# Down projection with high and low weight parts as one 512-column operand, and the feed-forward slots dealt anew

**Profile.** How to read it: one execution, slowest core, us unless ns; L and a number is a source line. 1 busy time by engine, 2 the same in 40 slices (tenths; PEclk the granted TensorE clock), 3 DMA queues, 4 the chain that set the end, 5 groups by cost and what they waited for, 6 DMA issues and landing times.

```text
span 178.1 us, 3579 instructions
## 1 busy us (share of the span) xinstructions
PE 165.8 (93%) x1316; PEld 154.5 (87%) x1317; DVE 132.6 (74%) x436; ACT 72.6 (41%) x133; POOL 83.7 (47%) x88
## 2 busy tenths in 40 slices
PE   7959478999999999999999999999999999999992
PEld 2434138999999999998999999998999999999991
DVE  0699987899977998999779997999487733333343
ACT  3499603854445353321342633302544143222240
POOL 2599829799399422540434214602543023333320
PEclk9995799999999999999999999999999999999998
DMA  4999742540000000400000003100000013000001
GB/s 141 297 404 305 230 123 70 169 88 4 0 0 4 6 0 0 90 3 0 4 0 2 4 0 48 40 4 0 0 4 2 0 20 72 2 4 0 0 0 59
DMA packets 4881, 9.77 MB, mean 55 GB/s; under 512 B 480, under 2 KB 3120, under 8 KB 4864
## 3 DMA queue, kind: packets, MB, share of 16 engines
q1 hardware_dynamic: 4816, 9.47, 18.1%
q0 software_dynamic: 48, 0.08, 0.1%
HBM read 7.98 MB, written 1.05 MB: 51 GB/s over the span
## 4 chain that ended last, share of the span: by engine, by line
PE 70%; DVE 25%; issue 2%; ACT 1%; POOL 1%; DVEq 0%; POOLq 0%
PE gate L348 22%; PE down L386 21%; PE up L348 19%; DVE work L594 9%; DVE top L590 8%; PE gate L395 2%; DVE xs L731 1%; DVE h L708 1%; DVE h L699 1%; PE misc L302 1%; PE misc L318 1%; PE misc L316 1%; PE misc L294 1%; ACT silu_sb L501 1%; PE up L277 1%
## 5 line engine op out<-in xcount | busy, mean ns | idle before, releaser
L810 POOL TENSOR_TENSOR h_lo<-h,h_hi 128x512 fp32r<-128x512 f32 x32 | 41.4, 1294 | 77.3 <-ACT h_hi L512 77.3
L512 ACT ACTIVATE h_hi<-h 128x512 fp32r<-128x512 f32 (+1 forms) x36 | 21.9, 608 | 48.4 <-DVE h L708 39.7
L348 PE MATMUL gate<-yT_hi,w_hi 128*128 128x256 f32 x136 | 36.0, 288 | 1.2 <-DVE h L708 0.6
L348 PE MATMUL gate<-yT_hi,w_lo 128*128 128x256 f32 x136 | 34.5, 278 | 0.0
L699 DVE TENSOR_TENSOR h<-gate,c_sb 128x512 f32<-128x512 f32 (+1 forms) x24 | 15.4, 642 | 22.9 <-ACT gate L499 20.9
L348 PE MATMUL up<-yT_hi,w_hi 128*128 128x256 f32 x128 | 32.3, 277 | 0.0
L348 PE MATMUL up<-yT_hi,w_lo 128*128 128x256 f32 x128 | 32.3, 277 | 0.0
L386 PE MATMUL down<-w_hi,h_hi 128*128 128x256 f32 x128 | 31.9, 283 | 0.0
L386 PE MATMUL down<-w_lo,h_hi 128*128 128x256 f32 x128 | 31.7, 281 | 0.0
L805 POOL TENSOR_TENSOR w_lo<-raw,w_hi 128x1024 fp32r<-128x1024 f32 (+1 forms) x13 | 29.8, 2301 | 1.0 <-DVE y L628 0.9
L348 PEld LDWEIGHTS gate<-yT_hi,w_hi 128*128 128x128 f32 x136 | 25.6, 188 | 2.1 <-issue 2.0
(11 more groups left out here) (126 smaller groups left out, 249.7 us busy)
## 6 DMA issues: line engine op xcount, KB each, us to landing
raw<-wpack SPq DMA_DIRECT2D x12, 512.0 KB, 4.4
xs<-x SPq DMA_DIRECT2D x4, 256.0 KB, 6.9
out<-xs SPq DMA_DIRECT2D x8, 128.0 KB, 2.1
c_sb<-cT SPq DMA_DIRECT2D x4, 128.0 KB
raw<-wpack SPq DMA_DIRECT2D x1, 256.0 KB, 2.6
qk_sb<-qk_in SPq DMA_DIRECT2D x1, 192.0 KB, 5.5
qk_sb<-qk_in SPq DMA_DIRECT2D x1, 96.0 KB, 2.5
const_sb<-const POOLq DMA_DIRECT2D x1, 80.0 KB, 3.6
```

What stands on the lines that cost most here:

```text
L348: last = pe.matmul(dst[s % 2][:, q * NTOK:(q + 1) * NTOK], w[:, wk], y_part[:, g, k * NTOK:(k + 1) * NTOK], start=(y_part is yT_hi and k = ...
L512: act.activation(h_hi[rows, s % 3, 0:cols], h32[rows, s % 2, 0:cols], ACT.Copy).then_inc(hhi_done, 1)
L810: pool.tensor_tensor(h_lo[:, s % 3, :], h32[:, s % 2, :], h_hi[:, s % 3, :].bitcast(F32), ALU.subtract).then_inc(hlo_done, 1)
```

**Old kernel.**

- time, median of 3: 179.61 us (179.55 to 180.31)
- profiled execution: 179.87 us, span 178.1 us
- TensorE matmul busy: 165.8 us, 93%
- VectorE busy: 132.6 us, 74%
- ScalarE, GpSimd busy: 72.6 us, 41%; 83.7 us, 47%
- mean granted TensorE clock: 0.977
- chain that ended last: PE 70%, DVE 25%

**Computes.**

```python
# adjacency of ctx, the 76 largest of 256 per row kept
thr = top_k(sim, 76)[0][:, :, -1:]
A = sigmoid(sim) * (sim >= thr); A = (A + A.swapaxes(-1, -2)) * 0.5
x = x + tanh(g_xattn) * ((1 - gamma) * layernorm(x) + gamma * A)
# feed-forward on t = layernorm(x)
moe = sum_e combine[:, e] * (silu(t @ wg[e]) * (t @ wu[e])) @ wd[e]      # 8 experts x 176
sh = (silu(t @ swg) * (t @ swu)) @ swd                                   # 704
x = x + tanh(g_ffn) * (moe + sh * sigmoid(t @ shared_gate))
```

**Change tried.** The high and low weights lie in one tile, so that the down projection can take both as one moving operand of 512 columns: the product by the high weights lands in the left half of a bank, that by the low ones in the right half. Each bank now holds one row half, first the shared sums, then the expert sums. Slot 2 now holds the last shared chunk and the tail (18 matmuls in gate_up, 10 in down), slots 3 to 7 two expert chunks each, slot 8 the last expert chunk (12 and 6). The side-by-side form is used in slots 3 to 7 (3 to 5 in the last batch). The shared sums are added to xs between slots 2 and 3, the right halves in one addition after the last side-by-side slot, the left halves at the end. The slot of an operation of VectorE is told in its loop at the end of the diff.

```diff
-C_SLOT = SH_CH // 2
-C_SLOTS = PAIRS - C_SLOT
+C_SLOT = SH_CH // 2 + 1
+C_SLOTS = SLOTS - C_SLOT
...
+def chunks_of(m):
+    if m < SH_CH // 2:
+        return 2 * m, 2 * m + 1
+    if m < C_SLOT:
+        return SH_CH - 1, CHUNKS
+    return tuple(c for c in (2 * m - 1, 2 * m) if c < CHUNKS)
...
+def side_by_side_low(g, m):
+    return C_SLOT <= m < (SLOTS - 3 if g == NB - 1 else SLOTS - 1)
...
-        down_ps = [bank("down0"), bank("down1")]
+        down_both = ctx.enter_context(nc.psum_tensor("down", [P, 2, 512], F32))
+        down_ps = [down_both[:, r, :] for r in range(2)]
...
-        w_hi = sb("w_hi", [P, WCOLS], F32R)
-        w_lo = sb("w_lo", [P, WCOLS], F32R)
+        w_both = sb("w_both", [P, 2, WCOLS], F32R)
+        w_hi, w_lo = w_both[:, 0, :], w_both[:, 1, :]
...
             def down(s):
...
-                if m == C_SLOT and g >= 1:
-                    pe.wait_ge(moe_added, g)
-                chunks = (2 * m, 2 * m + 1)
+                if m == C_SLOT:
+                    pe.wait_ge(shared_added, 2 * (g + 1))
+                if m > C_SLOT and side_by_side_low(g, m - 1) and not side_by_side_low(g, m):
+                    pe.wait_ge(low_added, g + 1)
+                chunks = chunks_of(m)
...
+                def high_times_both(q, r):
+                    at = wd_at(chunks[q])[1]
+                    first = m in (0, C_SLOT) and q == 0
+                    if side_by_side_low(g, m):
+                        pe.matmul(down_ps[r][:, :], h_hi[:, s % 3, rows(q, r)], w_both[:, :, at:at + D],
+                                  start=first, stop=False, skip_group_check=True)
+                        return None
+                    pe.matmul(down_ps[r][:, 0:D], h_hi[:, s % 3, rows(q, r)], w_hi[:, at:at + D],
+                              start=first, stop=False, skip_group_check=True)
+                    return pe.matmul(down_ps[r][:, 0:D], h_hi[:, s % 3, rows(q, r)], w_lo[:, at:at + D],
+                                     start=False, stop=chunks[q] == CHUNKS, skip_group_check=True)
...
+                if m == SLOTS - 1:
+                    high_times_both(0, 0)
                     low_made(pe, s)
+                    low_times_high(0, 0).then_inc(first_rows_done, 1)
+                    high_times_both(0, 1)
+                    low_times_high(0, 1).then_inc(down_done, 1)
                     return
...
-            def add_moe(b):
-                xb = xs[:, 2 * b:2 * b + 2, :]
-                dve.wait_ge(down_done, SLOTS * b + PAIRS)
-                dve.scalar_tensor_tensor(xb, down_ps[0][:, :].rearrange("p (r n) -> p r n", r=2), c_ffn, xb,
-                                         ALU.mult, ALU.add).then_inc(moe_added, 1)
+            def add_shared(b):
+                dve.wait_ge(shared_done, b + 1)
+                dve.wait_ge(down_done, SLOTS * b + C_SLOT)
+                for r in range(2):
+                    xr = xs[:, 2 * b + r, :]
+                    dve.scalar_tensor_tensor(xr, down_ps[r][:, 0:D], shared_w[:, b, r:r + 1], xr,
+                                             ALU.mult, ALU.add).then_inc(shared_added, 1)
+            def add_low(b):
+                xb = xs[:, 2 * b:2 * b + 2, :]
+                last = max(m for m in range(SLOTS) if side_by_side_low(b, m))
+                dve.wait_ge(shared_added, 2 * (b + 1))
+                dve.wait_ge(down_done, SLOTS * b + last + 1)
+                dve.scalar_tensor_tensor(xb, down_both[:, :, D:2 * D], c_ffn, xb, ALU.mult, ALU.add).then_inc(low_added, 1)
+            def add_experts(b):
+                dve.wait_ge(low_added, b + 1)
                 for r in range(2):
                     xr = xs[:, 2 * b + r, :]
-                    dve.scalar_tensor_tensor(xr, down_ps[1][:, r * D:(r + 1) * D], shared_w[:, b, r:r + 1], xr,
-                                             ALU.mult, ALU.add).then_inc(out_done, 1)
+                    dve.wait_ge(*((first_rows_done, b + 1) if r == 0 else (down_done, SLOTS * (b + 1))))
+                    dve.scalar_tensor_tensor(xr, down_ps[r][:, 0:D], c_ffn, xr, ALU.mult, ALU.add).then_inc(out_done, 1)
...
                 if m == 0:
                     if b < NB:
                         topk_rounds(b, 0, 1)
-                    if g >= 1:
-                        tail_lo(g - 1)
                     route_first(g)
                     route_second(g)
...
                 hidden(s)
                 if m == 0 and g >= 1:
-                    add_moe(g - 1)
+                    add_low(g - 1)
                 if m == 1 and g >= 1:
-                    add_shared(g - 1)
+                    add_experts(g - 1)
+                if m == 4:
+                    add_shared(g)
                 if m <= 2 and b < NB:
                     topk_rounds(b, *TOPK_DONE[m:m + 2])
+                if m == 2:
+                    tail_lo(g)
                 if m == 5 and b < NB:
                     adjacency(b)
-            tail_lo(NB - 1)
-            add_moe(NB - 1)
-            add_shared(NB - 1)
+                if m == 7 and b == NB:
+                    add_low(g)
+            add_experts(NB - 1)
```

More of the change, by code:

```diff
@@ L41 @@
 TAIL = E * EI + SI - CHUNKS * P
-PAIRS = CHUNKS // 2
-SLOTS = PAIRS + 1
+SLOTS = CHUNKS // 2 + 1
 TOPK = int(NTOK * 0.3)
@@ L49 @@
 TOPK_DONE = [1, 2, 4, 6, 8, ROUNDS]
-C_SLOT = SH_CH // 2
-C_SLOTS = PAIRS - C_SLOT
+C_SLOT = SH_CH // 2 + 1
+C_SLOTS = SLOTS - C_SLOT
 BIG = 3.0e38
-assert 2 * PAIRS == CHUNKS and TAIL == 64 and NTOK == 2 * P
+assert SH_CH == 5 and CHUNKS == 16 and TAIL == 64 and NTOK == 2 * P
 PIECE = 1024
[L58 to L61, removed]
+PIECES = [("gu", (0, 1)), ("gu", (2, 3)), ("wd", (0, 1, 2, 3)), ("gu", (4, CHUNKS)),
+          ("gu", (5, 6)), ("gu", (7, 8)), ("wd", (4, 5, 6, 7)), ("gu", (9, 10)), ("gu", (11, 12)),
+          ("wd", (8, 9, 10, 11)), ("gu", (13, 14)), ("wd", (12, 13, 14, 15)), ("gu", (15,))]
 C_IOTA, C_HALF, C_SCAL, C_GW = P, P + 8, P + 9, P + 12
@@ L71, with place, columns @@
 WARM_LOAD, WARM_COPY, WARM_TOPK, WARM_Y = 7, 3, 7, 12
+def place(kind, chunk):
+    for n, (what, chunks) in enumerate(PIECES):
+        if what == kind and chunk in chunks:
+            return n, n * PIECE + chunks.index(chunk) * (512 if kind == "gu" else 256)
 def gu_at(chunk):
-    n = PIECES.index(("tail", CHUNKS) if chunk == CHUNKS else ("gu", chunk - chunk % 2))
-    return n, n * PIECE + (0 if chunk == CHUNKS else 512 * (chunk % 2))
+    return place("gu", chunk)
 def wd_at(chunk):
[L82 to L87, removed]
+    if chunk == CHUNKS:
+        n, col = gu_at(CHUNKS)
+        return n, col + 256
+    return place("wd", chunk)
+def chunks_of(m):
[4 more added lines that the diff above has]
+    return tuple(c for c in (2 * m - 1, 2 * m) if c < CHUNKS)
+def columns(m):
+    return NTOK * len(chunks_of(m))
+def side_by_side_low(g, m):
+    return C_SLOT <= m < (SLOTS - 3 if g == NB - 1 else SLOTS - 1)
 def build(nc, x, qk_in, const, wpack, out):
@@ L186, in build @@
             "stat2_step", "mv2_done", "y_done", "ylo_done", "route_step", "dz_done", "comb_done"))
-        t2_done, hid_done, moe_added, out_done, k_copied, shared_done = (sem(n) for n in (
-            "t2_done", "hid_done", "moe_added", "out_done", "k_copied", "shared_done"))
+        t2_done, hid_done, shared_added, low_added, out_done, k_copied, shared_done = (sem(n) for n in (
+            "t2_done", "hid_done", "shared_added", "low_added", "out_done", "k_copied", "shared_done"))
+        first_rows_done = sem("first_rows_done")
         lg_copied, tail_lo_done = sem("lg_copied"), sem("tail_lo_done")
@@ L226, in qk_bank @@
             return (up_ps[1], gate_ps[0], gate_ps[1], up_ps[0])[b]
-        def shared_cols(m):
-            return min(max(SH_CH - 2 * m, 0), 2) * NTOK
         def low_made(eng, s):
-            if s % SLOTS == PAIRS:
+            eng.wait_ge(hlo_done, s + 1)
+            if s % SLOTS == C_SLOT - 1:
                 eng.wait_ge(tail_lo_done, s // SLOTS + 1)
-            else:
-                eng.wait_ge(hlo_done, s // SLOTS * PAIRS + s % SLOTS + 1)
         block = ctx.enter_context(nc.Block())
@@ L333, in gate_up @@
                     pe.wait_ge(t2_done, s - 1)
-                chunks = (2 * m, 2 * m + 1) if m < PAIRS else (CHUNKS,)
-                for q, c in enumerate(chunks):
+                for q, c in enumerate(chunks_of(m)):
                     n, col = gu_at(c)
@@ L339, in gate_up @@
                         pe.wait_ge(wlo_done, n + 1)
-                    banks = (gate_ps, up_ps) if m < PAIRS else (gate_ps,)
+                    banks = (gate_ps, up_ps) if c < CHUNKS else (gate_ps,)
                     for y_part, made, parts in ((yT_hi, yhi_done, (w_hi, w_lo)), (yT_lo, ylo_done, (w_hi,))):
@@ L360, in down @@
                     pe.wait_ge(out_done, 2 * g)
-                if m == C_SLOT and g >= 1:
-                    pe.wait_ge(moe_added, g)
-                chunks = (2 * m, 2 * m + 1)
-                if g == 0:
[L365 to L370, removed]
```

(119 more changed lines are left out.)

**Forecast.** Matmuls were taken to bound the kernel in steady state, with VectorE the near rival beside slots 0 to 4. The terms 4.2 + 1.5 + 0.3 - 0.5 - 1.0 = +4.5 us gave 184.1 us, range 181.2 to 186.0.

**Outcome.** The kernel now needs 5.3% more time.

| | before | after |
|---|---|---|
| time, median | 179.81 us (179.55 to 180.31) | 189.17 us (188.42 to 189.92) |
| ratio | | 1.0529, 95% interval 1.0495 to 1.0563 |
| profiled execution | 179.87 us, span 178.1 us | 188.52 us, span 186.7 us |
| mean granted TensorE clock of it | 0.977 | 0.953 |

What follows compares the result with a forecast made beforehand.

Steps and rivals of the forecast that it cites:

- the waits named for batches 1 and 2: TensorE waits for VectorE at down of slot 3 and gate_up of slot 5, together 2.1 us in each batch.
- Batch 0, the step that failed: In batch 0 no additions from an earlier batch push VectorE, so the waits there cost 1.5 us.
- The wait of gate_up in slot 5: With six matmuls fewer in slot 2, TensorE arrives 0.68 us sooner, VectorE's work stays as long; the wait grows by that.
- The wait of down for the additions: Down of slot 3 waits about 1.45 us: VectorE needs 4.3 us after slot 3's product, TensorE has 2.75 us of matmuls.
- The way to the other side: Hidden VectorE slack lands the additions before slot 5's gate_up ends, giving 178.3 us; faster by over 0.5% had chance 0.12.
- Fusing: In the down projection 72 pairs become one operand, saving 0.007 us each, 0.5 us in all.
- A shorter end: One 512-wide addition (0.76 us) and one half leave the kernel's tail, saving about 1.0 us.
- a wait for the right halves' addition: At the end of the kernel, a wait for low_added costs 0.3 us.

**Why the prediction was wrong.**

It forecast 184.1 us with a range of 181.2 to 186.0; measured were 189.17. The direction was right, and so were the waits named for batches 1 and 2; the size was half, because batch 0 was priced too low. The main cause of the 9.4 us is the order of VectorE's work. The kernel was run with two of its operations moved: the additions of the shared sums from behind slot 4's product to behind slot 3's, and the tail's subtraction from behind slot 2's rounds to just before slot 3's product. With nothing else touched it took 181.46 us; with most of one top-k round left out as well, 179.33 us, where the kernel before took 179.8.

**Batch 0, the step that failed.** "In batch 0 no earlier additions (0.87) push VectorE, so I take 1.5": batch 0 lost 4.35 us. The forecast priced the tail's subtraction at nothing ("VectorE's work up to there stays as long"), and overlooked that the diff moves it from the start of the next batch to slot 2, where in batch 0 GpSimd is still splitting weights. It took 2.62 us for 0.42: GpSimd's subtraction of 2.40 us had begun 0.07 us earlier, and VectorE's ended 0.3 us behind it. That made the wait before slot 5's gate_up 3.36 us, and behind it the granted clock was down to 0.59 to 0.67 between the levels of 1.2 and 2.4 GHz: that gate_up took 4.6 us, where in batches 1 and 2 it took 3.0 behind a wait of 1.3. With this subtraction alone moved away from GpSimd's work it took 0.42 us, the clock stayed up, and batch 0 gave back 2.73 us; with the additions moved too it gave 4.12. The 1.62 us that batch 0 lost with the subtraction alone moved are near the 1.5 of the forecast, so what failed is the long subtraction and the clock behind it.

The Trainium skill, "SBUF — State Buffer", section "SBUF: two separate sides", says that VectorE and GpSimd share one pair of SBUF ports as an exclusive lock: a VectorE operation with two SBUF inputs and a GpSimd operation that reads SBUF do not share it, and the one that comes second waits for the other to end. The trace agrees: 2.62 us against 0.42 for the same operation, with its end 0.3 us behind GpSimd's, and no delay of operations that take one input from PSUM. That GpSimd's work made the subtraction long is shown by the move; that its two SBUF inputs are the reason rests on this rule, as no run changed them.

**The wait of gate_up in slot 5.** Six matmuls fewer in slot 2 were to let TensorE arrive 0.68 us sooner, and so a wait of 0.3 grow to about 1.0. It grew to 1.33 in batches 1 and 2. The 0.3 more came from VectorE: in batch 2 slot 3's product ended 20.26 us behind the first logits, for 19.97 before the change. This is where the subtraction's 0.42 us went: it used to stand ahead of an idle stretch of VectorE (1.09 us) and now stands where VectorE has none. That is read from the traces; no run put the subtraction back in its old place.

**The wait of down for the additions.** The forecast had the two additions end 4.3 us after slot 3's product, TensorE ready after 2.75, a wait of 1.45 us. In batch 2 the additions ended after 4.2 us (127.96 to 132.17), but the 24 matmuls of gate_up took 2.98 us (128.11 to 131.09), as the first four behind a wait took 0.71 us for 0.47; the wait was 1.22. Moving the additions one slot earlier took these waits away and gave 1.39 and 1.32 us in batches 1 and 2. The mechanism was right, the size 0.2 too large.

Together the forecast had 2.1 us for each of batches 1 and 2; measured were 2.30 and 2.28. That this is so close is in part luck: one wait was 0.2 shorter and the other 0.3 longer than forecast. The way to the other side, slack of VectorE that would have the additions done before gate_up of slot 5 ends, did not come: they ended 1.1 us behind it.

**Fusing.** The forecast had 0.007 us for each of 72 pairs, 0.5 us. With the two moves made, undoing only the wide operand cost 0.7 us by the medians (intervals overlap) and about 0.010 us a pair by the traces. The size is right: this gain could never carry the change. The Trainium skill, "TensorE: Matmul & The Clock Gate", section "Back-to-back issue gap", gives a fixed 2.5 ns to an isolated matmul beside its columns, by which one matmul for two would save an estimated 0.2 us over 72 pairs; the measured 0.010 us a pair is more, and the measurement decides.

**The end.** A shorter end (-1.0) and a wait for the right halves' addition (+0.3) were to leave -0.7, with the last batch's part of the fusing about -0.8; the last batch and the end gave -0.15 together. From the start of the last matmul to the end of the span it is 3.1 us for 3.8, so the term of 1.0 was oversized by 0.4: the DMA and the last addition stay. Slot 8 of the batch before also brings two more matmuls into this stretch (an estimated 0.2 us). The wait of 0.3 us is there: the right halves' addition ended at 179.90, and the next matmul of down started at 180.05, an estimated 0.3 us later than by the pace of 0.114 us a matmul from the last four of gate_up (from 179.32).

**The sum of what was missed.** The forecast was 4.9 us short. With its part of the fusing in each batch, about 3.0 of that is batch 0, 0.3 each batches 1 and 2, 0.6 the last batch and the end; 0.2 the other way lies ahead of the first logits. The span of the profiled execution grew by 8.6 us, the median by 9.4, which is the remaining 0.8. The four executions of the changed kernel have spans of 186.7, 188.1, 186.6 and 188.0 us at mean clocks of 0.953, 0.991, 0.963 and 0.990, so the two longer ones lift the median. Only the first of the four has a trace here, so what the longer two do otherwise is open.

**What to carry to other kernels.**

VectorE was busy 74% of the span, and full in the stretch that mattered. Price an addition to such an engine by that stretch, and follow it from the last operation that releases the bottleneck to the next one. When an operation only moves, ask two things: whether its new place has idle time ahead of the next release, as the old one had, and what the other engines do there, in each repetition and above all in the first, where the weights are still being prepared. Making the bottleneck engine's work shorter ahead of a wait gains nothing: here six matmuls moved behind the wait turned into 0.7 us of waiting a batch.

**What the runs showed of the hardware.**

- A VectorE subtraction of 64x256 with two SBUF inputs took 2.62 us beside a GpSimd subtraction of 2.40 us, and 0.42 us without it; it ended 0.3 us behind GpSimd's. Products of 128x256 and 64x256 with one PSUM input took 0.41 and 0.42 us beside GpSimd's work.
- After 3.36 us without a matmul the granted clock fell to 0.67 and 0.59 (means of two stretches) for about 4.5 us; it also fell behind 3.46 us in the kernel with the additions moved (0.58 from 48 to 51 us). Behind waits of 0.4 to 1.3 us it stayed at 1.00.
- One matmul of 512 columns instead of two of 256 with the same stationary operand saved about 0.010 us.
